# Windowed attention in a transformer: four buffers for the exponentials instead of two

## What was changed

`pr` gets one buffer for each of the four groups. `less_max` of a group then waits for the transposes of the same group one step earlier, and no longer for those of the group two before it. All operations and their order on each engine stay as they are. The mask, which is loaded once into the first two buffers ahead of the steps, stays there; `mx`, `sums`, `rsum` and `pT` keep two buffers.

```diff
--- before.py
+++ after.py
@@ -713,8 +713,8 @@
         nf = sb("nf", [P, 2, 2, 2 * CT])
 
         tab = sb("tab", [P, 2, 2, 2, 2, CT])
-        pr = sb("pr", [P, 2, SEQ])
-        wmask = pr
+        pr = sb("pr", [P, NG, SEQ])
+        wmask = pr[:, 0:CHUNKS, :]
         mx = sb("mx", [P, 2, 8])
         sums = sb("sums2", [P, 2, 8])
         rsum = sb("rsum", [P, 2, 8])
@@ -961,7 +961,7 @@
                 pe.wait_ge(s_nrm, at(n, g))
                 o = take(f"turn{g}", n)
                 for k in range(4):
-                    mm = pe.transpose(o[:, k * P:(k + 1) * P], pr[:, g % 2, k * P:(k + 1) * P], ident[:, :])
+                    mm = pe.transpose(o[:, k * P:(k + 1) * P], pr[:, g, k * P:(k + 1) * P], ident[:, :])
                 mm.then_inc(s_turn, 1)
 
             def weigh(n, g):
@@ -1123,7 +1123,7 @@
 
             def exponentials(n, g):
                 act.wait_ge(s_sub, at(n, g))
-                nc.scalar.activation(pr[:, g % 2, :], pr[:, g % 2, :], ACT.Exp, scale=QK_SCALE).then_inc(s_ex, 1)
+                nc.scalar.activation(pr[:, g, :], pr[:, g, :], ACT.Exp, scale=QK_SCALE).then_inc(s_ex, 1)
 
             def turned(n, g):
                 due(act, s_weigh, back(n, g, 2))
@@ -1217,7 +1217,7 @@
 
             def normalise(n, g):
                 pool.wait_ge(s_rs, at(n, g))
-                x = pr[:, g % 2, :].rearrange("p (c j) -> p c j", j=2 * WIN)
+                x = pr[:, g, :].rearrange("p (c j) -> p c j", j=2 * WIN)
                 nc.gpsimd.tensor_tensor(x, x, rsum[:, g % 2, :].unsqueeze(2).broadcast_to([P, 8, 2 * WIN]), ALU.mult)\
                     .then_inc(s_nrm, 1)
 
@@ -1284,16 +1284,16 @@
                 nc.vector.tensor_reduce(mx[:, g % 2, :], windows(bank(f"score{g}")), AX.X, ALU.max).then_inc(s_max, 1)
 
             def less_max(n, g):
-                due(dve, s_turn, back(n, g, 2))
+                due(dve, s_turn, at(n - 1, g))
                 dve.wait_ge(s_max, at(n, g))
-                nc.vector.tensor_tensor(windows(pr[:, g % 2, :]), windows(bank(f"score{g}")),
+                nc.vector.tensor_tensor(windows(pr[:, g, :]), windows(bank(f"score{g}")),
                                         mx[:, g % 2, :].unsqueeze(2).broadcast_to([P, 8, 2 * WIN]), ALU.subtract)\
                     .then_inc(s_sub, 1)
 
             def denominators(n, g):
                 due(dve, s_rs, back(n, g, 2))
                 dve.wait_ge(s_ex, at(n, g))
-                nc.vector.tensor_reduce(sums[:, g % 2, :], windows(pr[:, g % 2, :]), AX.X, ALU.add).then_inc(s_sum, 1)
+                nc.vector.tensor_reduce(sums[:, g % 2, :], windows(pr[:, g, :]), AX.X, ALU.add).then_inc(s_sum, 1)
 
             def inverse_denominators(n, g):
                 due(dve, s_nrm, back(n, g, 2))
```

## The computation

```python
def local_attention(q, k, v):              # b, h, n, d = 8, 16, 512, 64
    bq, bk, bv = (t.reshape(b, h, n // 32, 32, d) for t in (q, k, v))
    bk2, bv2 = look(bk), look(bv)          # each window and the one before it
    sim = jnp.einsum('bhwie,bhwje->bhwij', bq, bk2) * 8.0
    sim = jnp.where(mask, -jnp.finfo(sim.dtype).max, sim)
    attn = jax.nn.softmax(sim, -1)
    return jnp.einsum('bhwij,bhwje->bhwie', attn, bv2).reshape(b, h, n, d)

for i in range(6):
    x = attn_layer(shift_tokens(x), ...) + x   # QKV, l2norm, rotary, local_attention, Wo
    x = ffn_layer(shift_tokens(x), ...) + x    # layernorm, W1, a * gelu(gate), W2
```

## Baseline

| what | before |
|---|---|
| median of 2 runs | 701.01 us (698.37 to 703.65) |
| profiled execution | 699.04 us; span of the slowest core 697.3 us |
| spans of the 8 cores | 691.2 to 697.3 us |
| TensorE busy with matmuls | 514.4 us (74% of the span) |
| VectorE busy | 502.2 us (72%) |
| ScalarE busy | 477.7 us (69%) |
| GpSimd busy | 342.6 us (49%) |

### Profiler output for the unedited kernel

How to read it: one execution, slowest core, us unless ns; L and a number is a source line. 1 busy time by engine, 2 the same in 40 slices (tenths; PEclk the granted TensorE clock), 3 DMA queues, 4 the chain that set the end, 5 groups by cost and what they waited for, 6 DMA issues and landing times.

```text
span 697.3 us, 19384 instructions; the slowest of 8 cores (691.2 to 697.3 us)
## 1 busy us (share of the span) xinstructions
PE 514.4 (74%) x7888; PEld 356.9 (51%) x7888; DVE 502.2 (72%) x1023; ACT 477.7 (69%) x777; POOL 342.6 (49%) x226
## 2 busy tenths in 40 slices
PE   2743401333457487999999999998999999999984
PEld 1412200112123346767676767685858676767663
DVE  1799999999971184868677777776777677786842
ACT  2069999999685454676767675767767676757542
POOL 2025977878520183728281827273646454554520
PEclk9855555555555598999999999999999999999997
DMA  7000000000000245443735293518261737072610
GB/s 222 30 0 2 0 0 1 0 0 1 0 1 0 93 101 145 97 111 92 216 85 124 58 247 81 129 33 230 85 168 22 193 102 194 7 184 56 150 36 15
DMA packets 37751, 57.72 MB, mean 83 GB/s; under 512 B 3808, under 2 KB 30944, under 8 KB 36384
## 3 DMA queue, kind: packets, MB, share of 16 engines
q1 hardware_dynamic: 37664, 56.49, 31.4%
HBM read 19.26 MB, written 0.26 MB: 28 GB/s over the span
## 4 chain that ended last, share of the span: by engine, by line
PE 54%; DVE 3%; issue 3%; POOL 2%; ACT 2%; DMA 1%; SPq 0%; POOLq 0%; DVEq 0%; ACTq 0%
PE pb L919 11%; PE pb L982 7%; PE pb L954 6%; PE pb L935 5%; PE pb L1016 5%; PE pb L994 5%; PE pb L928 5%; PE pb L964 3%; PE pb L1034 2%; DVE gl L1340 2%; PE pb L999 1%; DMA qkn<-nf 1%; PE pb L945 1%; PE pb L1007 1%; POOL m L1215 1%
## 5 line engine op out<-in xcount | busy, mean ns | idle before, releaser
L283 POOL TENSOR_TENSOR W<-W 128x1280 f32<-128x1280 f32 x47 | 108.0, 2320 | 72.2 <-ACT W L479 72.2
L1221 POOL TENSOR_TENSOR pr<-pr,rsum 128x512 f32<-128x512 f32 x48 | 49.5, 1042 | 167.5 <-DVE rsum L1301 167.5
L1254 DVE TENSOR_TENSOR m<-pb,tab 128x1024 f32<-128x1024 f32 x96 | 111.8, 1216 | 27.3 <-ACT sq L1090 26.8
L479 ACT ACTIVATE W<-S,lam 128x512 f32<-128x512 f32 (+3 forms) x256 | 118.3, 549 | 17.8 <-DVE lam L590 16.6
L1215 POOL TENSOR_TENSOR m<-m 128x1024 f32<-128x1024 f32 x48 | 112.1, 2356 | 0.0
L595 DVE BATCH_NORM_STATS2 stats<-W 128x6 f32<-128x512 f32 (+3 forms) x256 | 103.4, 477 | 1.2 <-ACT W L485 0.7
L1273 DVE SCALAR_TENSOR_TENSOR nf<-pb,m 128x1024 f32<-128x1024 f32 x48 | 58.6, 1222 | 37.9 <-POOL m L1215 16.0
L1209 POOL TENSOR_TENSOR sqs<-sq 128x512 f32<-128x512 f32 x48 | 61.0, 1273 | 44.5 <-ACT sq L1090 44.5
L1090 ACT ACTIVATE sq<-pb 128x1024 f32<-128x1024 f32 x48 | 49.1, 1025 | 29.6 <-PE pb L919 29.5
L1095 ACT ACTIVATE pb<-pb,cst 128x512 f32<-128x512 f32 x48 | 31.6, 659 | 39.4 <-PE pb L935 39.4
L954 PEld LDWEIGHTS pb<-qkn 64*32 64x32 f32 x3072 | 44.9, 107 | 24.7 <-issue 24.7
(11 more groups left out here) (142 smaller groups left out, 1070.8 us busy)
## 6 DMA issues: line engine op xcount, KB each, us to landing
qkn<-nf SPq DMA_DIRECT2D x96, 256.0 KB, 3.8
vr<-v SPq DMA_DIRECT2D x12, 768.0 KB, 6.1
wqkv_sb<-wqkv SPq DMA_DIRECT2D x12, 384.0 KB, 6.2
wqkv_odd<-wqkv SPq DMA_DIRECT2D x12, 384.0 KB, 5.9
wo_sb<-wod SPq DMA_DIRECT2D x6, 512.0 KB, 4.3
vr<-v SPq DMA_DIRECT2D x18, 128.0 KB, 6.3
w_sb<-w1d SPq DMA_DIRECT2D x6, 341.0 KB, 6.3
rope<-consts SPq DMA_DIRECT2D x1, 1536.0 KB, 12.5
```

The source lines that it names most:

```text
L283: engine.tensor_tensor(w, w, w, ALU.mult).then_inc(square_due(i, h)[0], 1)
L479: ins = nc.scalar.activation(W[:, i % WRING, h, c], S[:, q % SRING, h, c], ACT.Abs_reciprocal_sqrt, bias=lam[:, q, m:m + 1])
L1221: nc.gpsimd.tensor_tensor(x, x, rsum[:, g % 2, :].unsqueeze(2).broadcast_to([P, 8, 2 * WIN]), ALU.mult)\
L1254: nc.vector.tensor_tensor(out[:, g % 2, :, :].rearrange("p b n -> p (b n)"), bank(f"qk{g}"), tab[:, n % 2, kind, :, :, :].rearrange("p b a ...
```

## Measured

New time over old: 0.9788, so faster.

With four buffers the kernel is faster: the ratio to the kernel before is 0.9788, with a 95% interval from 0.9735 to 0.9841. That interval crosses 0.98, so whether the gain is over 2% stays undecided. Times around 686 us go with it (701.0 x 0.9788 = 686.1); the median of all 11 timed runs is 690.07 us (684.49 to 706.83), because it also holds executions in which the cores of one die ran at a lower granted clock, which the ratio leaves out.

A forecast was written before the change was run, and what follows sets the result against it. TensorE, almost without a gap in the second part, was taken to set the end. Removing its 16.7 us of waits for the gated product gave 701.0 - 16.7 = 684.3 us; the forecast was 684.5 us, range 679 to 691.

The forecast's parts named there:

- this wait goes whole: TensorE before the last FFN product: its wait for the gated product, 1.52 us in the body shown, disappears entirely.
- the subtraction's wait: VectorE, group 2: of 25.3 us in 12 waits only 16.7 lie on TensorE's path; transposes already covered the rest.
- The step that missed: Whole kernel: all 16.7 us of TensorE's waits for the gated product are subtracted, 701.0 - 16.7 = 684.3 us.
- the nearest thing behind: Shifted copy of the values, before the weighing: a late third transfer could give back 1 to 3 us.
- late landings only in odd steps: Shifted values: a third transfer in every other body could land some tenths late, giving back 1 to 3 us.
- their slack: Second transfer of the shifted values: issued at 408.27, 6.3 us to land, 414.6 against the weighing at 415.06.
- The strongest way to the other side: TensorE's 1.5 us return whole as waits for shifted values or VectorE's for rotated transfers: 699 to 701 us, or 703.

## Afterwards

### Why the prediction was right in its mechanism and wrong in its sum

**The mechanism was right.** The main cause of the gain is one wait on VectorE: with two buffers, the subtraction for group 2 stood still until TensorE had transposed group 0, the gated product of the FFN came behind it in VectorE's order, and TensorE waited 1.52 us per body for the gated product. The prediction said that this wait goes whole and that TensorE goes straight on into the FFN product. It did: of 18.3 us in 12 waits of TensorE on the gated product only the 2.2 us of the last step are left on the slowest core. Four buffers with that one wait put back took as long as the kernel before (ratio 1.0009, interval 0.9979 to 1.0038), and two buffers with the gated product moved ahead of the subtraction had nearly the whole gain (0.9811, interval 0.9765 to 0.9856).

**That the subtraction's wait was not worth its full length was right.** VectorE had waited 25.3 us in 12 waits, 2.1 us each; the prediction counted only the 16.7 us, 1.52 us a body, that reached TensorE. With the shifted copies of the values left out of five of six layers, so that TensorE could not wait for them, a body took 1.64 us less than before, near the 1.52 and far from the 2.1. A larger tile and the freed wait of group 3, both in the run that put the wait of group 2 back, brought nothing.

**The step that missed is the sum.** It subtracted all eleven waits, 16.7 us, and came to 684.3 us; it named the shifted copy of the values (the rows of the window before, which the weighing reads) as the nearest thing behind, at 1 to 3 us, and left it out. The size of that term was wrong, and it belonged in the sum. TensorE came to the weighing 1.5 us earlier, and the transfers of the shifted values, whose issue stands behind those of the rotated heads in one queue, had often not landed. In the profiles the pace went from 36.01 to 34.82 us a body in the mean of the 8 cores: 1.19 us less instead of 1.52, which over eleven bodies is 13.1 instead of 16.7 us. With the shifted copies left out of five of six layers it was 34.37 us, so they cost 0.45 us a body, 4.9 us over eleven, where 1 to 3 had been named. That kernel took 682.35 us, ratio 0.9731 (0.969 to 0.9772). With the third small transfer of each odd step issued a step earlier, the kernel took 681.93 us, ratio 0.9726 (0.9686 to 0.9767), some 4.3 us under the change alone (its interval and that of the change alone overlap by 0.003), and the mean of the spans was 3.4 us lower.

**Which transfers were late.** The prediction expected late landings only in odd steps, from the third transfer. Of the 45 waits for these transfers between 290 and 660 us on the 8 cores, 28 were there (17.1 us): in one, the transfer issued at 369.70 us landed 6.84 us later and the weighing stood 1.07 us. But 17 were in even steps (11.4 us), which the prediction had taken as safe. It had read their slack off one body as 0.46 us (414.6 against 415.06 us; 413.48 + 1.56 is in fact 415.04), with the median of 6.3 us from issue to landing. A median does not bound such a wait: in the even step shown here (the chain of the slowest core: start us, us, what) the second transfer, issued at 473.66 us, landed 7.25 us later, and the weighing (L982) stood 0.97 us:

```profile
473.66 7.25 DMA vr<-v
480.91 0.24 issue
481.15 2.07 PE pb L982 x128
```

The trace before already had this, as on its slowest core the same transfer took from 5.7 to 7.4 us to land in 12 issues.

The Trainium skill says, in "DMA: Bandwidth & Descriptors", section "Issuing engines are not separate DMA queues", that DMAs started by the scalar, sync or gpsimd engine run on the same 16 DMA engines and interleave with each other. In this kernel one engine issues them all, so no run here shows it for several. In its one queue the transfer of 128 KB that took 6.84 us to land had 256 KB of a rotated head, 768 KB and another 128 KB issued ahead of it within 3.3 us.

**What the sum did not have at both ends.** The first of the FFN products started at 301.4 us in the mean of the 8 cores after, and at 303.9 us before: 2.5 us earlier, where 1.5 is the wait of that body itself. The other 1 us is not clear of the scatter, since the cores of one kernel differ by more than 5 us at this point (301.2 to 306.9 us before, 299.7 to 305.0 us after). From the eleventh FFN product to the end it took 30.5 us before and 31.2 us after, 0.7 us more. So the mean of the spans has 2.5 us from the start and 11.9 us from ten bodies, less 0.7 us at the end, which makes the 13.6 us by which it fell (694.4 to 680.8). In timed runs the change brought 701.0 x 0.0212 = 14.9 us of the 16.7 forecast. That the time came this near is in part luck: 3.6 of the 16.7 us did not arrive in the bodies, and a part of that was made up at the start and by the slowest core, which gained more than the mean of the cores.

**The strongest way to the other side** was that the 1.5 us come back whole as waits for transfers. About a quarter of them did, 0.3 to 0.45 us a body; the rest stayed, since of 88 steps (11 on each of the 8 cores) TensorE had to wait in 45, and there for 0.2 to 1.3 us and not for the whole 1.5.

### What to carry to other kernels

A wait of an engine that is not the bottleneck is worth only what stands behind it in that engine's order and is needed by the one that is: 25.3 us of VectorE's wait were 16.7 us of TensorE's, and the order of two instructions got nearly the same as twice the memory (ratio 0.9811 against 0.9788). Before counting a removed wait in full, list what else the bottleneck needs at the point where it will now arrive earlier, with the spread of its arrival over all bodies and not in one: here the median landing of 6.3 us fitted into the time and the 7.25 us of one body did not. Each term with less slack than the wait removed goes into the sum. Where cores scatter, compare the mean of all cores too: core 3 alone gave 1.12 us a body, and the 8 cores 1.19.

### What the runs showed of the hardware that was not expected

The time from issue to landing varied widely: in the kernel after, the second transfer of the shifted values, always 128 KB from the same line, took 5.5 to 8.5 us in its 12 issues on the slowest core, with a median of 6.2.

It is tempting to put the scatter of the cores down to this, and the runs do not show it. In the timed executions that the ratios rest on, the slowest and the fastest core lay 7.0 us apart in the mean before (3.4 to 10.4), where TensorE waited for VectorE, 8.3 us after (5.3 to 11.9), 4.6 us with the third transfer a step earlier (2.7 to 6.4), but again 8.0 us (5.7 to 9.9) where five of six layers left the transfers out. In the profiles most of the scatter before is there when the second part's first FFN product starts (301.2 to 306.9 us). Its cause is open.

At the very end, where TensorE works in short stretches between waits, its granted clock falls, and at different points: the last six FFN products took 1.56 us on seven of the eight cores before, and after 2.75 to 2.93 us on four of the eight, 2.11 us on a fifth. Rows of core 3 before and after (start us, us, operation, idle before), in whose last stretch (689.00 to 695.90 us, and 673.00 to 681.30 us) the granted clock was 0.70 and 0.52 of full speed in the mean:

```profile
689.24 1.56 PE L1034 MATMUL pb<-gl,w_sb 128*128 128x256 f32 x6 [1.43 <-DVE gl L1340]
```

```profile
673.37 2.93 PE L1034 MATMUL pb<-gl,w_sb 128*128 128x256 f32 x6 [2.30 <-DVE gl L1340]
```

The gap before it also grew, from 1.43 to 2.30 us, but the twelve products in front of the gap took 4.54 us instead of 5.49 (the granted clock in the 7 us with them was 0.76 and 0.55), and these two nearly cancel. What is left is the slower product itself, 1.37 us, and it is in the time of such a core: from the eleventh FFN product to the end core 3 took 30.42 us before and 31.80 us after. The run with the wait of group 2 put back, which is as slow as the kernel before, had such products (2.79 to 2.93 us) on five of its eight cores, so the gain of the change isn't what brings them.
